# Clearing two PSUM banks for a group's sums: a ScalarE copy of zeros in place of two TensorE products

## What was changed

The first products of `sum_part` on each pair of banks, which multiply three rows of ones by three rows of zeros, are left out. ScalarE gets a new stage `empty`, first in its order and with a lead of 1, that copies zeros to both banks. It waits for `collect` of two groups earlier, and TensorE waits for it.

```diff
-        zeros, zero_rows = sb("zeros", [P, W]), sb("zero_rows", [3, W], BF16)
+        zeros = sb("zeros", [P, W])
...
+        emptied = sem("emptied")
...
+            def empty(i, g, slot):
+                wait(act, gathered, g - 1)
+                nc.scalar.copy(part_ps[slot % 2][:, :, :], zeros[:, :].unsqueeze(1).to_broadcast([P, 2, W])).then_inc(emptied, 1)
+
...
-            paced(act, (gate_part, 2), (take, late - 1), (hid1_part, 4), (hid0_part, 6), (clear, late - 2), (stage, 8), ring=BODY)
+            paced(act, (empty, 1), (gate_part, 2), (take, late - 1), (hid1_part, 4), (hid0_part, 6), (clear, late - 2), (stage, 8), ring=BODY)
...
-            nc.vector.memset(zero_rows[:, :], 0.0)
...
-                wait(pe, gathered, g - 1)
-                for h in range(2):
-                    nc.tensor.matmul(part_ps[par][:, h, :], k["one_rows"][:, :], zero_rows[:, :], start=True, stop=True)
+                wait(pe, emptied, g + 1)
                 wait(pe, built, g + 1)
                 wait(pe, mixed_in, g + 1)
```

## What the kernel has to compute

```python
def _L0_gnn_ref(node_feats, edge_vec, edge_length, senders, receivers, ...):
    emb = _radial_embedding(edge_length)
    h = jax.nn.silu(emb @ mlp_w0 + mlp_b0)
    h = jax.nn.silu(h @ mlp_w1 + mlp_b1)
    w = (h @ mlp_w2 + mlp_b2).reshape(-1, 4, MUL)
    ...
    ss = xs[senders]
    vv = xv[senders]
    m0 = w[:, 0] * ss
    m1 = w[:, 1][:, :, None] * ss[:, :, None] * Y1[:, None, :]
    m2 = w[:, 2][:, :, None] * vv
    m3 = w[:, 3] * (jnp.einsum('emc,ec->em', vv, Y1) / SQ3)
    ...
    msg_s = jax.ops.segment_sum(mid_s, receivers, num_segments=num_nodes)
    msg_v = jax.ops.segment_sum(mid_v, receivers, num_segments=num_nodes)
    ...
```

## The kernel as it stood

| | value |
|---|---|
| time, median of 3 runs | 10189.4 us (10188.44 to 10206.15) |
| the profiled execution's own time | 10198.95 us |
| its span | 10197.3 us |
| PE busy in the span | 7840.7 us (77%) |
| DVE busy | 6694.0 us (66%) |
| ACT busy | 5159.8 us (51%) |
| POOL busy | 5436.5 us (53%) |
| the changed line's first and last start | 2151.2 and 2760.0 us |

### One profiled run, no edit

How to read it: one execution, slowest core, us unless ns; L and a number is a source line. 1 busy time by engine, 2 the same in 40 slices (tenths; PEclk the granted TensorE clock), 3 DMA queues, 4 the chain that set the end, 5 groups by cost and what they waited for, 6 DMA issues and landing times. The chain is left out here.

```text
span 10197.3 us, 211610 instructions
## 1 busy us (share of the span) xinstructions
PE 7840.7 (77%) x43682; PEld 5615.9 (55%) x43683; DVE 6694.0 (66%) x20512; ACT 5159.8 (51%) x12754; POOL 5436.5 (53%) x7086
## 2 busy tenths in 40 slices
PE   5899966679957877876788879657985588656968
PEld 1344435556546756755567778556634564455626
DVE  7999962266586565567788658556744585456848
ACT  0266644434464465465467559424562266423758
POOL 0277757746467715715766756674307741375403
PEclk9999987889988999999999889778997799877996
DMA  0000015622266787788887339546894589746988
GB/s 6 1 3 3 3 28 185 200 59 84 86 228 192 207 279 225 207 262 262 256 259 246 103 105 305 181 150 223 287 358 136 152 304 334 242 150 198 322 283 297
DMA packets 966464, 1889.39 MB, mean 185 GB/s; under 512 B 178651, under 2 KB 181856, under 8 KB 965852
## 3 DMA queue, kind: packets, MB, share of 16 engines
q1 hardware_dynamic: 828124, 1650.72, 47.7%
q0 software_dynamic: 137984, 234.70, 9.6%
HBM read 1059.55 MB, written 825.20 MB: 185 GB/s over the span
## 5 line engine op out<-in xcount | busy, mean ns | idle before, releaser
L773 POOL DMA_INDIRECT rows<-h,idx x1568 | 1548.5, 988 | 503.3 <-issue 466.0
L877 DVE TENSOR_TENSOR acc<-acc,part 128x128 f32 (+1 forms) x2744 | 843.2, 307 | 1357.5 <-issue 569.6
L1661 POOL COPY level<-near 128x128 f32 x2352 | 733.3, 353 | 730.1 <-PE z L1680 530.0
L1700 PE MATMUL spread<-z,select 128*128 128x128 f32 x4704 | 689.9, 293 | 294.3 <-issue 166.2
L936 PE MATMUL in<-ident,rows 128*128 128x128 f32 x1176 | 265.6, 366 | 736.1 <-DMA rows<-h,idx 736.1
L1700 PEld LDWEIGHTS spread<-z,select 128*128 128x128 f32 x4704 | 610.2, 203 | 368.4 <-issue 224.7
L2200 PE MATMUL y<-wide_sb,w_gin 128*128 128x512 f32 x1176 | 586.7, 626 | 192.5 <-ACT wide_sb L2170 184.7
L489 PE MATMUL look<-table,lo_t 128*128 128x392 f32 x1568 | 698.5, 527 | 6.8
L265 POOL DMA_INDIRECT sorted_r<-out_rows,idx x392 | 377.2, 962 | 584.9 <-DVE idx L391 426.9
L1688 ACT COPY z<-z 128x512 f32<-128x512 f32 x784 | 455.3, 581 | 457.5 <-PE z L1680 452.1
L1725 POOL TENSOR_TENSOR inverse<-spread,minus_half 128x4 f32<-128x4 f32 x392 | 465.8, 1188 | 378.1 <-DVE spread L1738 378.1
(11 more groups left out here) (365 smaller groups left out, 22299.4 us busy)
## 6 DMA issues: line engine op xcount, KB each, us to landing
near<-sum_r SPq DMA_DIRECT2D x686, 256.0 KB
wide_cols<-wide_sb SPq DMA_DIRECT2D x294, 512.0 KB
wide_in<-wide_cols SPq DMA_DIRECT2D x294, 512.0 KB
sum_r<-sum_sb SPq DMA_DIRECT2D x392, 256.0 KB, 2.2
own<-self_q SPq DMA_DIRECT2D x294, 256.0 KB
plus<-groups SPq DMA_DIRECT2D x294, 256.0 KB, 2.8
sum_r<-acc SPq DMA_DIRECT2D x294, 256.0 KB
groups<-y_t SPq DMA_DIRECT2D x294, 256.0 KB
```

Of the source, the lines that this page charges most:

```text
L773: nc.gpsimd.indirect_dma_start(rows[:, ring, j, :], None, table, bass.IndirectOffsetOnAxis(ap=idx[:, ring, j:j + 1], axis=0)).then_inc(cam ...
L877: nc.vector.tensor_tensor(to, to, of, ALU.add).then_inc(gathered, 1)
L1661: last = copy(level[:, slot % 2, j, :], near[:, slot, ds(spots[j], P)])
L1700: t = nc.tensor.matmul(spread_ps[par][:, j * P:(j + 1) * P], of[:, par, j, :], by[:, par, j, :], start=True, stop=True)
```

## On the chip

The edit saved 0.77% of the run time.

The changed kernel took 10119.26 us (median of 4 runs, 10104.18 to 10125.84) and the kernel before, run beside it, 10194.47 us (4 runs, 10188.44 to 10206.15). The ratio is 0.9923 with a 95% interval from 0.9906 to 0.994, so it is faster by 61 to 96 us. The forecast was 52 us, and the low end of its range, 10124 us, lies above the median.

A forecast was written before the change was run, and what follows sets the result against it. TensorE was taken to bound the stage; 98 groups losing 0.53 us each make 52 us, so 10189.4 - 52 = 10137 us. It predicted 10138 us, with a range of 10124 to 10164 us.

The forecast's parts named there:

- TensorE bounds the stage: Stage of the change: matmuls busy for all 100 us of 100 us at the full granted clock.
- the copy is free on ScalarE: ScalarE, each group: the 1.063 us copy fits in 3.73 us of idle time, with about 0.7 us to spare.
- VectorE and GpSimd allow the shorter group: Each group: VectorE needs 4.30 us and GpSimd 5.15 us, both under the new period of 5.96 us.
- the size of one term: TensorE's line: the two clearing products hold 0.53 us of a 6.49 us group, up to the first sum.
- The count of groups: Whole stage: 98 groups gain 0.53 us each, 52 us in all.
- its way to a slower kernel: ScalarE's copy drawn into the engines' loop: 0.53 us lost per group, about 10241 us; chance 0.03 for slower by over 0.2%.
- One small sum of the prediction: ScalarE: the copy can start at 2407.56 us and would end near 2408.65 us.

The follow-up runs named there:

- the second: The changed kernel once more, without an edit, against the kernel before: 10126.76 us (5 runs) beside 10193.23 us (9 runs), ratio 0.9927.

## Review

### Why the prediction was too small

That TensorE bounds the stage, and that what is taken out of its line shortens the group, was right. A group went from 6.49 to 5.76 us with TensorE busy all the time at full clock in both. The main cause of the measured gain is the two clearing products (16-bit ones with rows of zeros) taken out of TensorE's line: with the new copy kept and only the products put back, the group was again 6.49 us long and the kernel took 10193.97 us, against 10199.72 us of the kernel before it (ratio 0.9995, 0.9985 to 1.0005).

That the copy is free on ScalarE was right for all but a few groups. It takes 1.02 us in an idle time of 3.7 us, and with the copy left out the group stayed at 5.76 us and the stage took 582.2 us instead of 583.3 us. It was also right that VectorE and GpSimd allow the shorter group once the output products run.

The step that failed is the size of one term: the prediction took the two products to hold 0.53 us, the distance from their start to the start of the first sum, because it read no wait between them. They held 0.73 us. The hidden layer's products ahead of them took 0.54 us and take 0.45 us now, and the sums behind them took 1.89 us and take 1.78 us. With four clearing products instead of two a group got only 0.43 us longer, so two cost 0.43 us by themselves and 0.30 us for standing where they stood. With the same two products moved next to another 16-bit product, ahead of the gate's first one, the group was 0.30 us shorter with no work taken out.

The trace shows where the 0.30 us come from: the weights of the first sum were loaded with the sums and after 0.42 us of idle weight path, and with the products gone 0.11 us ahead of the sums, behind the products of the hidden layer. By the Trainium skill, page "TensorE: Matmul & The Clock Gate", section "Step-by-step: what each phase is for", TensorE can pull weight loads ahead of products in flight, so that the next weights load while this product runs. The trace agrees for rows of 32-bit products, and shows that this doesn't happen at a change to or from the 16-bit ones. The two changes cost the 0.30 us together, about 0.1 us in each of three distances: ahead of the clearing products, at them, and at the sums.

The count of groups was off the other way. The prediction took 98 groups to gain. In the first eight, where no output product runs, a group took only 4.77 us already, and there GpSimd's gathers, four in 5.03 us, leave little to gain. From the first sum to the first output product it was 40.1 us in both traces of the kernel before, 40.4 and 37.7 us in those of the changed one, and 39.8 us with the copy left out. One more group, at the start of the output products, kept its length (6.48 us, and 5.76 us with the copy left out). So the copy did cost about 1 us in all. TensorE did wait 0.72 us for the gate copy behind the copy of zeros in the first groups. The prediction had named such a loop as its way to a slower kernel, at 0.53 us a group; here it cost 0.6 us in eight groups together. The stage lost 64.3 us in one pair of traces and 67.1 us in the other, where 98 x 0.53 = 52 us had been forecast.

The measured difference, 75 us in the first comparison and 66 us in the second (intervals of the ratio 0.9906 to 0.994 and 0.9913 to 0.994), holds the 64 to 67 us of the stage and a rest. The unchanged code behind the stage took 7402.9 and 7404.1 us in two traces of the kernel before, and 7381.5 and 7402.2 us in two traces of the same changed kernel. So most of what the first comparison showed beyond the stage is scatter; a share of a few us is left open. The term's size alone does not put the time outside the range either: 64 us off the 10189.4 us that the prediction started from is 10125 us, just above its low end of 10124 us. The 10119.26 us of the first four runs lie below that end by the unexplained rest, and the 10126.76 us of the next five lie within it.

One small sum of the prediction is off without weight: the copy would end near 2407.56 + 1.06 = 2408.62 us, not 2408.65 us.

### What to carry to other kernels

A small product that stands between runs of another kind costs more than its own columns. Read the distances of its neighbours too, start to start, in the trace: what they hold in excess of the same products elsewhere is paid for the change, and moving the product next to its like gives it back (here 0.30 us a group). On an engine that is never idle, work moved to another engine's idle time is worth all of this, if the other engines allow the shorter period. Check that for the groups at the start too: where the period is shorter there, another engine can already set it, as the gathers did here.

### What the runs showed of the hardware

- Between runs of 32-bit products TensorE's weight loads start 0.11 to 0.22 us ahead of the product that uses them; at the change from 32-bit to 16-bit products and back that lead was gone, at 0.30 us for the two changes together. Whether it is the type, or the three rows of the weights, wasn't tried.
- One product of 3 rows by 512 columns in 16 bits costs 0.215 us in a row of its like, at the full granted clock.
- ScalarE writes 128x1024 zeros to PSUM in 1.017 us and to SBUF in 1.062 us, out of the same source.
- The same code of some 7,390 us took between 7378 and 7404 us in eight traces of kernels whose mean granted clock was 0.896 to 0.899, and differed by 21 us between two traces of the same kernel.
